# A vision kernel on eight cores: TensorE's blocks of code shifted, four loads moved between two stores, one sum pulled ahead

## The chip, the cores and the metric

The kernel runs on the 8 cores of one Trainium2 chip (two dies of four). Each core has TensorE (PE: matrix products; PEld: its weight loads), VectorE (DVE), ScalarE (ACT), GpSimd (POOL), and SyncE (SP), which here only issues DMAs. Each core takes 8 of 64 images and runs the same program; the cores don't talk to each other, but share the chip's memory. The metric is the device time of the slowest core in microseconds.

## The reference, cut to what matters

```python
h = tok(x)                                   # 36 patches of an image, 768 numbers each -> 256, + position
h = h + attn(layernorm(h))
h = h + ffn(layernorm(h))

# attn, 16 heads of 16, scores from a sum of five sines, not a softmax:
sim = q @ k.T / sqrt(16) / temp
scores = sum(alpha[f] * sin(2 * pi * sim / freq[f] + phi[f]) for f in range(5))
w = sigmoid(scores); w = w / (w.sum(-1) + 1e-10)
out = layernorm((w @ v) @ Wo.T + bo) * gamma + beta

# ffn, with two "butterfly" transforms of 10 stages over the 1024 hidden features:
y = butterfly(x @ W_exp + b_exp, up_weights)
y = gelu(y + up_bias)
y = butterfly(y, down_weights) @ W_con + b_con + down_bias
```

All is in fp32. A butterfly is linear, so the kernel folds it into the matrix beside it: `W_exp` with the up transform becomes `w_up`, and the down transform with `W_con` becomes `w_down`. Each fold goes in two halves (five stages each), with a transposition between them that is made by a store to DRAM and a load back.

## The kernel before, in words

The program is written by hand, engine by engine; the order on each engine is the order of its calls at the end of its function, and semaphores tie the engines together. A matrix product in fp32 shows as two rows of TensorE, each with a weight load.

TensorE's order: 8 products of zeros while nothing is loaded (`keep_clock`, L578); `tokens` (L390), 6 input pieces `front0` to `front5` of 4 rows each, with a wait for each piece; two layer-norm products; keys and queries of both head groups (`project`); `scores(0)` (L463; 32 products L475 and 8 products L484); `main_values(0)` (L513, 16 products), `rest_values` (L528), `scores(1)`, `main_values(1)`. Then it weaves the up fold (`fold_up_low`, L595, in two parts of 16 products), the sums over the five sines of each group (`accumulate(c)`, L501, c = 0 to 9) and the rest of the values, and does the first half of the down fold (L607). After the ten sums come the attention's products with the values (L540, L549), the bias fold (`fold_up_bias`, L627), the output projection (L570), the second half of the up fold (L617), the second half of the down fold (L607 again, behind a wait for `down_back`), and the two big layers (`hidden` L644, `contract` L650).

The sine chain: ACT, VectorE and POOL each make a part of the arguments, POOL rounds them (L999), VectorE takes the fraction (L1154), ACT the sine (L832), and TensorE sums it with its weight (L501) into a bank of PSUM that is held until the sigmoid. Between the steps, ACT and VectorE copy the folds' parts out of PSUM into `half_up` and `half_down` (`drain_up_low`, `drain_down_high`).

SP's order (L332 on): 15 loads one behind the other, then a wait until the first four parts of the up fold are copied, the first half of the up store (L360), a wait for the other four, the second half, a wait until both have landed, the four loads back (`w_exp<-up_scratch`, L363), four stores of the down half (L368), a wait until they have landed, and its four loads back (L372). POOL grows the butterfly factors (`grow`, L961) ahead of the sine chain (`up_low`, `down_high`, `up_high`) and behind it (`down_low`).

Of the kernel before, what the change touches and what calls it, by code (L numbers as in the profile page):

```python
# [23 lines left out]
P = 128  # L24
# [6 lines left out]
TT = 96  # L31
# [6 lines left out]
NF = len(FREQS)  # L38
# [4 lines left out]
HALF = 5  # L43
SPAN = 2 ** HALF
# [21 lines left out]
BANKS = 8  # L66
CLEARED = (1, 2, 3, 4)
FACTORS = sum(NB * 2 ** (r + 1) for r in range(HALF))
FACTOR_AT = [NB * (2 ** (r + 1) - 2) for r in range(HALF)]
# [42 lines left out]
def build(nc, t):  # L112
    turn = turn_order()
    with ExitStack() as ctx:
# [218 lines left out]
        def _(sp):  # L333
# [7 lines left out]
            load("wqk", w_attn[:, 0:2], t["wqk"])  # L341
            for h in ("up_low", "down_high", "up_high"):
                load(h, factors[h][:, :], t[h])
# [3 lines left out]
            load("w_con", w_con[:, :, :], t["w_con"])  # L347
            load("down_low", factors["down_low"][:, :], t["down_low"])
            load("bo", row_bo[:, :], t["rows"][2].partition_broadcast(TT))
            load("gamma", row_gamma[:, :], t["rows"][0].partition_broadcast(TT))  # L350

# [5 lines left out]
            for r in range(2):  # L357
                for g in range(DIAG):
                    wait_drained(sp, "fold", 0, r, g)
                sp.dma_start(up_slots[r], half_slots[:, r]).then_inc(up_stored, 16)  # L360
            sp.wait_ge(up_stored, 16 * 2)
            for g in range(DIAG):
# [23 lines left out]
        def _(pe):  # L386
# [3 lines left out]
            def tokens():  # L390

                tiles = [open_turn(pe, "tok", ek) for ek in range(EC)]
                for c in range(len(CHUNKS) - 1):
                    pe.wait_ge(loaded[f"front{c}"], 16)
                    for ek in range(EC):
                        for k in range(CHUNKS[c], CHUNKS[c + 1]):
                            ins = pe.matmul(tiles[ek][:, 0:TOKENS], w_tok[:, k, ek * P:(ek + 1) * P], xT[:, k, :],  # L397
                                            start=(k == 0), stop=(k == KC - 1))
                            if k == KC - 1:
                                close_turn(ins, "tok", ek)  # L400

            def token_means():
# [87 lines left out]
            def accumulate(c):  # L490
# [8 lines left out]
                for x in (0, 2, 1):  # L499
                    width = min(MAIN, COLS - x * MAIN)  # L500
                    ins = pe.matmul(held[hg][PART_BANK[x]][:, PART_AT[x]:PART_AT[x] + width],  # L501
                                    alpha_diag[:, hg, x * NF + f, :], n[:, c % NBUF, x * MAIN:x * MAIN + width],
                                    start=(f == 0 and x < 2), stop=(f == NF - 1), skip_group_check=True)
                ins.then_inc(acc_done, 1)
# [78 lines left out]

            def zero_rest_of_sums():

                free = held[0][0][:, ACC_AT[1]:]
                pe.matmul(free, zeros[:, 0:P], zeros[:, 0:512 - ACC_AT[1]], start=False, stop=True, skip_group_check=True)

# [87 lines left out]
            project("k", 1, 1)  # L676
            project("q", 0, 1)
            scores(0)
            pe.wait_ge(loaded["wvo"], 16)
# [3 lines left out]
            scores(1)  # L683
            main_values(1)
            pe.wait_ge(loaded["w_exp"], 16)
            pe.wait_ge(grow_step["up_low"], HALF)
            fold_up_low(0)
            main_values(2)
            accumulate(0)
            zero_rest_of_sums()  # L690
            main_values(3)
            accumulate(1)
            fold_up_low(1)
# [262 lines left out]
        def _(pool):  # L956
# [57 lines left out]
            for h in ("up_low", "down_high"):  # L1014
                for r in range(HALF):
                    grow(h, r)
            for r in range(HALF - 1):
                grow("up_high", r)
            pool.wait_ge(loaded["small"], 16)
# [9 lines left out]
            for hg in range(HG):  # L1029
                for q in range(QUADS):  # L1030
                    spread_vr(hg, q)
            for r in range(HALF):
                grow("down_low", r)
# [424 lines left out]
```

## Time and profile before

| what | value |
|---|---|
| median of 3 runs (lowest to highest) | 89.95 us (89.48 to 90.6) |
| the profiled execution | 89.32 us |
| its span, slowest of 8 cores (range) | 87.8 us (82.5 to 87.8) |
| busy on the slowest core | PE 75.9 (86%), DVE 50.8 (58%), ACT 45.0 (51%), POOL 29.5 (34%) |
| its chain of waits by engine | PE 60%, DMA 16%, issue 8%, DVE 7%, ACT 3% |
| bytes | 11.01 MB by DMA; HBM read 8.46 MB, written 2.40 MB |
| DMAs that the change moves | `f_up_high` and `f_down_low` 248.0 KB each, `row_bo` and `row_gamma` 96.0 KB each |

The span runs from the first to the last instruction of a core; the time of the execution holds 1.5 us more around it. In the chain of waits each piece is followed back to what released it, and "issue" is time in which the engine waited for nothing that the profile shows. A row of TensorE is one of the two passes of an fp32 product. DMA queues are told apart by their kind: `hardware_dynamic` carries data, `instruction` carries code for the engines.

### The profile page before, as it was taken

To read this page: it belongs to the slowest core of one execution; us is meant where nothing else is said; L and a number is where in the kernel's file an instruction comes from. 1 tells how busy PE (TensorE), PEld (TensorE's weight loads), DVE (VectorE), ACT (ScalarE), POOL (GpSimd) and SP (SyncE) were. 2 spreads that over 40 slices of the span, in tenths; PEclk is the share of its full clock that TensorE was granted. 3 is DMA by queue.
4 is the path that set the end of the run, shared out by engine and by line. 5 is a ranking of instruction groups with operands and counts; after the bars stand their busy time and mean duration, and the time that the engine had idled before them with its cause. 6 is when DMAs were issued, how large, how long until landed. Compare 5 with 4: busy or idle time off the path is not lost.

```text
span 87.8 us, 2600 instructions; the slowest of 8 cores (82.5 to 87.8 us)
## 1 busy us (share of the span) xinstructions
PE 75.9 (86%) x880; PEld 56.7 (65%) x880; DVE 50.8 (58%) x130; ACT 45.0 (51%) x98; POOL 29.5 (34%) x56
## 2 busy tenths in 40 slices
PE   2999997993994689999999994899978999999970
PEld 2986674770863448576788681578964786777640
DVE  4105965088883799897999875013988154222230
ACT  2406930576797586694969903102445977222200
POOL 6920001875378387778397100000300300000000
PEclk9999999999999999999999999659999999999999
DMA  0989999999710001959304999079602000000012
GB/s 10 256 156 276 300 285 290 394 359 323 223 33 7 7 0 58 166 87 141 43 0 116 232 236 366 15 188 188 115 0 2 7 0 0 0 0 0 0 67 67
DMA packets 6527, 11.01 MB, mean 125 GB/s; under 512 B 1716, under 2 KB 4980, under 8 KB 6004
## 3 DMA queue, kind: packets, MB, share of 16 engines
q1 hardware_dynamic: 6516, 10.86, 48.6%
q8 instruction: 7, 0.11, 0.6%
q14 instruction: 4, 0.03, 0.1%
HBM read 8.46 MB, written 2.40 MB: 124 GB/s over the span
## 4 chain that ended last, share of the span: by engine, by line
PE 60%; DMA 16%; issue 8%; DVE 7%; ACT 3%; SPq 1%; POOL 1%; DVEq 0%; ACTq 0%; POOLq 0%
PE bank L650 9%; DMA up_scratch<-half_up 9%; PE bank L644 9%; PE bank L397 9%; DMA w_exp<-up_scratch 6%; PE bank L581 5%; PE bank L570 4%; PE bank L501 3%; PE bank L475 3%; PE bank L595 2%; DVE rb L1078 2%; PE bank L528 2%; PE bank L513 2%; PE bank L607 2%; PE bank L388 2%
## 5 line engine op out<-in xcount | busy, mean ns | idle before, releaser
L501 PE MATMUL bank<-front,alpha_diag 128*128 128x288 f32 (+1 forms) x60 | 13.2, 369 | 0.0
L501 PEld LDWEIGHTS bank<-front,alpha_diag 128*128 128x128 f32 x60 | 9.4, 190 | 2.7 <-issue 1.0
L999 POOL TENSOR_SCALAR front<-u 128x648 f32<-128x648 f32 x10 | 8.7, 871 | 5.0 <-DVE u L1166 4.4
L1154 DVE SCALAR_TENSOR_TENSOR front<-front,u 128x648 f32<-128x648 f32 x10 | 9.3, 934 | 0.1
L644 PE MATMUL bank<-xnT,w_up 128*128 128x288 f32 x32 | 8.8, 409 | 0.0
L650 PE MATMUL bank<-gT,w_down 128*128 128x288 f32 x32 | 8.8, 411 | 0.0
L832 ACT ACTIVATE front<-front 128x648 f32<-128x648 f32 x10 | 7.3, 742 | 2.2 <-DVE front L1154 2.1
L959 POOL TENSOR_TENSOR rstd<-var,half_pow 96x3 f32<-96x3 f32 x2 | 1.7, 852 | 19.1 <-DVE var L1105 19.1
L397 PE MATMUL bank<-front 128*128 128x288 f32 x24 | 7.7, 476 | 0.0
L650 PEld LDWEIGHTS bank<-gT,w_down 128*128 128x128 f32 x32 | 5.9, 190 | 2.2 <-issue 0.7
L894 ACT ACTIVATE gT<-acc,hid_bias 128x288 f32<-128x288 f32 x8 | 4.0, 531 | 6.4 <-DVE acc L1139 6.4
L1139 DVE TENSOR_TENSOR acc<-bank,rb 128x288 f32<-128x288 f32 x8 | 3.5, 455 | 6.5 <-PE bank L644 6.3
L644 PEld LDWEIGHTS bank<-xnT,w_up 128*128 128x128 f32 x32 | 5.9, 190 | 1.9 <-issue 0.5
L397 PEld LDWEIGHTS bank<-front 128*128 128x128 f32 x24 | 5.3, 231 | 2.3 <-issue 0.9
L788 ACT ACTIVATE alpha_diag<-small 128x128 f32<-128x128 f32 x15 | 4.5, 388 | 4.1 <-DMA small<-in_small 4.1
L1166 DVE TENSOR_SCALAR u<-s,turns 128x288 f32<-128x288 f32 x10 | 5.7, 573 | 0.7 <-ACT s L812 0.7
L581 PE MATMUL bank<-zeros 128*128 128x128 f32 x20 | 4.5, 398 | 1.7 <-POOL zeros L1008 1.7
L990 POOL TENSOR_SCALAR u<-s,turns 128x72 f32<-128x72 f32 x10 | 5.4, 542 | 0.9
L581 PEld LDWEIGHTS bank<-zeros 128*128 128x128 f32 x20 | 4.2, 302 | 1.9 <-issue 1.7
L827 ACT ACTIVATE u<-s,turns 128x288 f32<-128x288 f32 x10 | 5.2, 525 | 0.1
L755 ACT ACTIVATE w_up<-bank 128x512 f32<-128x512 f32 x4 | 2.4, 597 | 5.3 <-PE bank L617 5.3
L475 PE MATMUL bank<-qm,kT 32*32 32x72 f32 x128 | 2.7, 222 | 2.8 <-ACT qm L778 1.5
(130 smaller groups left out, 136.8 us busy)
## 6 DMA issues: line engine op xcount, KB each, us to landing
front<-in_front SPq DMA_DIRECT2D x6, 272.0 KB, 6.4
w_exp<-in_w_exp SPq DMA_DIRECT2D x1, 1028.0 KB, 12.6
up_scratch<-half_up SPq DMA_DIRECT2D x2, 514.0 KB
w_exp<-up_scratch SPq DMA_DIRECT2D x4, 257.0 KB, 4.8
w_con<-in_w_con SPq DMA_DIRECT2D x1, 1024.0 KB, 15.5
down_scratch<-half_down SPq DMA_DIRECT2D x4, 256.0 KB, 5.9
w_con<-down_scratch SPq DMA_DIRECT2D x4, 256.0 KB, 4.9
w_attn<-in_wqk SPq DMA_DIRECT2D x1, 512.0 KB, 8.5
```

Of the source, the lines that this page charges most:

```text
L397: ins = pe.matmul(tiles[ek][:, 0:TOKENS], w_tok[:, k, ek * P:(ek + 1) * P], xT[:, k, :], start=(k == 0), stop=(k == KC - 1))
L475: ins = pe.matmul(out, kT[rows, hg, img * TOK:img * TOK + MAINK], qm[rows, hg, :, img * TOK:(img + 1) * TOK], start=True, stop=True, skip_ ...
L501: ins = pe.matmul(held[hg][PART_BANK[x]][:, PART_AT[x]:PART_AT[x] + width], alpha_diag[:, hg, x * NF + f, :], n[:, c % NBUF, x * MAIN:x * ...
L581: pe.matmul(banks[bank][:, 512 - cols:], zeros[:, 0:P], zeros[:, 0:cols], start=start, stop=True, skip_group_check=True)
L644: ins = pe.matmul(b[:, 0:TOKENS], w_up[:, k, m * P:(m + 1) * P], xnT1[:, k, :], start=(k == 0), stop=(k == EC - 1))
L650: ins = pe.matmul(y_tile(ek), w_down[:, m, ek * P:(ek + 1) * P], gT[:, m, :], start=(m == 0), stop=(m == NB - 1))
L827: act.activation(part(u[:, c % UBUF], 0), part(s[:, hg], 0), ACT.Identity, bias=turns[:, at:at + 1], scale=1.0 / FREQS[f]).then_inc(u_read ...
L832: act.activation(n[:, c % NBUF, :], n[:, c % NBUF, :], ACT.Sin, scale=-SIN_SCALE).then_inc(sin_ready, 1)
L990: pool.tensor_scalar(u[:, c % UBUF, 2 * MAIN:], s[:, hg, 2 * MAIN:], 1.0 / FREQS[f], turns[:, at:at + 1], ALU.mult, ALU.add).then_inc(u_re ...
L999: pool.tensor_scalar(n[:, c % NBUF, :], u[:, c % UBUF, :], 1.0, ROUND, ALU.mult, ALU.add).then_inc(rounded, 1)
L1154: dve.scalar_tensor_tensor(out=n[:, c % NBUF, :], in0=n[:, c % NBUF, :], scalar=ROUND, in1=u[:, c % UBUF, :], op0=ALU.subtract, op1=ALU.su ...
L1166: dve.tensor_scalar(part(u[:, c % UBUF], 1), part(s[:, hg], 1), 1.0 / FREQS[f], turns[:, at:at + 1], ALU.mult, ALU.add).then_inc(u_other_r ...
```

## The change

Four edits. In `tokens`, behind the second input piece, TensorE does 36 products of 32x32 zeros with 4 columns each (`spacers`). Of SP's loads, `up_high`, `down_low`, `bo` and `gamma` are issued between the two halves of the up store, no longer in the first burst; POOL grows `up_high` behind the sine chain. TensorE's `accumulate(0)` stands ahead of `fold_up_low(0)`, and `accumulate(1)` ahead of `main_values(3)`. The bank into which the first sum goes is cleared by one product of 512 zero columns ahead of `scores(0)`, in place of the one of 152 columns behind the first sum; so the first sum no longer opens that bank itself.

```diff
+SPACERS = 36
...
-            for h in ("up_low", "down_high", "up_high"):
+            for h in ("up_low", "down_high"):
                 load(h, factors[h][:, :], t[h])
...
-            load("down_low", factors["down_low"][:, :], t["down_low"])
-            load("bo", row_bo[:, :], t["rows"][2].partition_broadcast(TT))
-            load("gamma", row_gamma[:, :], t["rows"][0].partition_broadcast(TT))
...
                 sp.dma_start(up_slots[r], half_slots[:, r]).then_inc(up_stored, 16)
+                if r == 0:
+                    for h in ("up_high", "down_low"):
+                        load(h, factors[h][:, :], t[h])
+                    load("bo", row_bo[:, :], t["rows"][2].partition_broadcast(TT))
+                    load("gamma", row_gamma[:, :], t["rows"][0].partition_broadcast(TT))
...
+                    if c == 1:
+                        spacers()
...
-                                    start=(f == 0 and x < 2), stop=(f == NF - 1), skip_group_check=True)
+                                    start=(f == 0 and x < 2 and (hg, x) != (0, 0)), stop=(f == NF - 1),
+                                    skip_group_check=True)
...
+            def spacers():
+
+                for _ in range(SPACERS):
+                    pe.matmul(banks[BANKS - 1][0:SPAN, 512 - RESTK:], zeros[0:SPAN, 0:SPAN], zeros[0:SPAN, 0:RESTK],
+                              start=True, stop=True, skip_group_check=True)
...
+            keep_clock(1, cols=512, bank=BANKS - 2)
             scores(0)
...
             main_values(1)
+            accumulate(0)
             pe.wait_ge(loaded["w_exp"], 16)
             pe.wait_ge(grow_step["up_low"], HALF)
             fold_up_low(0)
             main_values(2)
-            accumulate(0)
-            zero_rest_of_sums()
+            accumulate(1)
             main_values(3)
-            accumulate(1)
             fold_up_low(1)
...
-            for r in range(HALF - 1):
-                grow("up_high", r)
...
                     spread_vr(hg, q)
+            for r in range(HALF - 1):
+                grow("up_high", r)
```

On TensorE, from the token stage to the scores, the order was (`zeros` is the tile of zeros, `front` the input, `hc` the centred tokens, `qm` and `kT` the queries and keys):

```order
L397 MATMUL bank<-front 128x288 x12
L581 MATMUL bank<-zeros 128x128
L408 MATMUL bank<-h,averages 128x288 x2
L581 MATMUL bank<-zeros 128x128
L458 MATMUL bank<-hc,w_attn 128x288
L423 MATMUL bank<-sq,averages 128x288 x2
L458 MATMUL bank<-hc,w_attn 128x288 x7
L475 MATMUL bank<-qm,kT 32x2x36 x32
```

and is now:

```order
L400 MATMUL bank<-front 128x288 x4
L593 MATMUL bank<-zeros 32x4 x36
L400 MATMUL bank<-front 128x288 x8
L587 MATMUL bank<-zeros 128x128
L413 MATMUL bank<-h,averages 128x288 x2
L587 MATMUL bank<-zeros 128x128
L463 MATMUL bank<-hc,w_attn 128x288
L428 MATMUL bank<-sq,averages 128x288 x2
L463 MATMUL bank<-hc,w_attn 128x288 x7
L587 MATMUL bank<-zeros 128x512
L480 MATMUL bank<-qm,kT 32x2x36 x32
```

The 36 small products stand between the second and the third input piece, and one wide product of zeros ahead of the scores; all that follows stands 37 products later in the program. On TensorE around the first part of the up fold (`accumulate` is the three products with `alpha_diag`) the order was

```order
L513 MATMUL bank<-w_attn,xnT 32x64 x16
L595 MATMUL bank<-w_exp,grown_up_low 32x257 x16
L513 MATMUL bank<-w_attn,xnT 32x64 x16
L501 MATMUL bank<-front,alpha_diag 128x288
L501 MATMUL bank<-front,alpha_diag 128x72
L501 MATMUL bank<-front,alpha_diag 128x288
L587 MATMUL bank<-zeros 128x152
L513 MATMUL bank<-w_attn,xnT 32x64 x16
```

and is now

```order
L519 MATMUL bank<-w_attn,xnT 32x64 x16
L506 MATMUL bank<-front,alpha_diag 128x288
L506 MATMUL bank<-front,alpha_diag 128x72
L506 MATMUL bank<-front,alpha_diag 128x288
L602 MATMUL bank<-w_exp,grown_up_low 32x257 x16
L519 MATMUL bank<-w_attn,xnT 32x64 x16
```

The first sum stands ahead of the fold, and the zero product behind it is gone. On SP, around the up store, there stands now

```order
L336 DMA w_con<-in_w_con 128x2048
L358 DMA up_scratch<-half_up 128x4x257
L336 DMA f_up_high<-in_up_high 128x496
L336 DMA f_down_low<-in_down_low 128x496
L336 DMA row_bo<-in_rows 96x256
L336 DMA row_gamma<-in_rows 96x256
L358 DMA up_scratch<-half_up 128x4x257
```

Before, the two halves of the up store stood in one row, and the four loads ahead of them, `f_up_high` behind `f_down_high` and the other three behind `w_con`.

## Rows read from the trace of the kernel before

**Rows 1.** Spans of the cores, with mean granted clock.

```profile
core 7: 87.8 us, clock 0.981
```

**Rows 2.** Chain of waits, core 7; columns: start us, us, what.

```profile
1.72 3.75 PE bank L581 x16
...
13.05 0.22 PE bank L581 x2
...
23.21 0.28 PE bank L484 x14
...
26.25 0.24 PE bank L475 x2
26.49 1.22 issue
27.71 1.20 PE bank L475 x62
...
30.95 0.43 issue
...
38.15 8.05 DMA up_scratch<-half_up
...
47.55 5.69 DMA w_exp<-up_scratch
...
54.20 0.98 issue
55.18 0.39 PE bank L627 x4
...
55.56 2.64 PE bank L570 x6
...
66.65 1.49 PE bank L607 x60
```

**Rows 3.** Timeline, TensorE, core 7, 20 to 32 us: start, us, work, [idle before].

```profile
22.01 1.20 PE L475 MATMUL bank<-qm,kT 32*32 32x72 f32 x64 [1.54 <-ACT qm L778]
...
27.71 1.20 PE L475 MATMUL bank<-qm,kT 32*32 32x72 f32 x62 [1.22 <-issue]
...
30.30 0.65 PE L595 MATMUL bank<-w_exp,grown_up_low 32*32 32x257 f32 x13 [0.67 <-ACT s L812]
```

**Rows 4.** DMA queues, windows 22.4-23.3, 23-25, 25-26.3, 52.5-54: packets, MB, share.

```profile
q14 instruction: 1, 0.01, 3.2%
...
q1 hardware_dynamic: 188, 0.22, 38.4%
...
q8 instruction: 1, 0.02, 5.2%
...
q8 instruction: 1, 0.02, 4.4%
```

**Rows 5.** Chain of waits, core 1.

```profile
37.26 6.91 DMA up_scratch<-half_up
...
62.80 1.48 PE bank L607 x61
```

**Rows 6.** Chain of waits, core 6.

```profile
38.28 8.27 DMA up_scratch<-half_up
...
56.16 1.47 PE bank L570 x6
...
65.59 1.49 PE bank L607 x61
```

**Rows 7.** Timeline, TensorE, token stage, core 3 and then core 6.

```profile
8.11 1.21 PE L397 MATMUL bank<-front 128*128 128x288 f32 x4 [1.08 <-DMA front<-in_front]
...
8.27 1.21 PE L397 MATMUL bank<-front 128*128 128x288 f32 x4 [0.38 <-DMA front<-in_front]
```

**Rows 8.** Timeline, VectorE, core 7.

```profile
37.21 0.76 DVE L1040 COPY half_up<-bank 128x257 f32<-128x257 f32 x2 [0.30 <-PE bank L595]
```

**Rows 9.** Timeline, SP's DMA issues, core 7.

```profile
6.34 0.67 SPq L335 DMA_DIRECT2D f_up_high<-in_up_high  x1
...
33.84 4.69 SPq L360 DMA_DIRECT2D up_scratch<-half_up  x2
```

**Rows 10.** Busy time by window, core 7; the last three: clock, DMA share, GB/s.

```profile
20.00:22.00 2.00, 0.47 (x2) 0.03 (x2) 1.78 (x5) 1.51 (x3) 1.01 (x4) 1.00 0.90 318
36.00:38.00 2.00, 2.00 (x40) 1.23 (x39) 1.70 (x5) 1.21 (x4) 1.80 (x3) 1.00 1.12 62
56.00:58.00 2.00, 2.00 (x6) 1.21 (x5) 0.00 (x0) 0.05 (x1) 0.00 (x0) 0.50 0.19 35
```

More of the change, by code:

```diff
@@ L582, in keep_clock @@
                               skip_group_check=True)
-            def zero_rest_of_sums():
-                free = held[0][0][:, ACC_AT[1]:]
-                pe.matmul(free, zeros[:, 0:P], zeros[:, 0:512 - ACC_AT[1]], start=False, stop=True, skip_group_check=True)
+            def spacers():
+                for _ in range(SPACERS):
+                    pe.matmul(banks[BANKS - 1][0:SPAN, 512 - RESTK:], zeros[0:SPAN, 0:SPAN], zeros[0:SPAN, 0:RESTK],
+                              start=True, stop=True, skip_group_check=True)
             def fold_up_low(r):
```

## The prediction, as it was put on record before the changed kernel ran

> **What bounds it now.** I read the spans first. The eight cores end between 82.5 and 87.8 us, and the metric is the slowest, core 7 [rows 1]. The profiled execution took 89.32 us, 1.5 over that span and 0.63 under the median of 89.95, so I make the sum on core 7's span and carry the difference to the median.
>
> Core 7's chain of waits [rows 2] has three kinds of pieces. TensorE works at the start and in the last 21.15 us (from 66.65 to 87.8), which the change leaves alone. In the middle stand two transfers in a row: the store of the half-folded up matrix (8.05 us) and its way back (5.69). Between them is time put down to nothing: 1.22 us at 26.49, 0.43 at 30.95, 0.98 at 54.20.
>
> What is that "issue" time? In the timeline TensorE does two rows of the second scores, stops, and does the other 62; the same code ran through at 22.01 [rows 3]. From that stop to the one inside L595 stand those 62 rows, 16 of L484, 32 of L513 (a product makes two) and 13 of L595: 123, each with a weight load, makes 246 instructions, and some ten semaphore waits bring it to about 256. So stops come every 256 instructions of 64 bytes, which is 16 KB. The trace has a queue of instruction packets, one of 0.02 MB just before the resumption at 27.71: one between 25 and 26.3, and from 23 to 25 only 188 packets of late input [rows 4]. I read the stops as TensorE waiting for its next block of code, whose packet went only when the inputs were done. The stop in L627 is three blocks after the one in L595 (about 1467 instructions into the program), and its packet went at 52.5 to 54, in the middle of the transfers [rows 4].
>
> The Trainium skill (Runtime: NRT & Kernel Launch, Instruction fetch mechanics) says that crossing a 16 KiB boundary costs one tail bump, "mostly hidden". By that rule the first part of the change would buy nothing. The trace disagrees with "hidden": 1.22 and 0.98 us idle [rows 2, 3]. What it would mean here if the idle pieces had another cause is rival E.
>
> Last, core 1 shows a second limit: its chain runs only through transfers, up store, down store, down return, and then the down fold L607. The up store landed at 44.17 (37.26+6.91) and the fold began at 62.80 [rows 5]: 18.6 us, whatever TensorE does. Core 6's landed at 46.55 and its fold began at 65.59 [rows 6]: 19.0, and that fold was set by TensorE, so the transfers need no more. This limit stands right under the slow cores.
>
> **The change, part by part** (core 7, core 6 beside it).
>
> 1. *36 zero products in the token stage.* Each is two rows and two loads, 144 instructions. The nearest row is the smallest product shown, L484 with 36 columns: 14 rows in 0.28 us, 20 ns each [rows 2], but those alternate between two places of the array, these hit one. Above stands the full zero product, L581, two rows in 0.22: 110 ns. I take 23 ns, near the row that it is like: 72 x 23 = 1.65 us; ends 1.4 and 7.9. Cover: the wait for the third input piece. On core 3 that is 1.08 us [rows 7], and its next piece is late too, so there the cost is near zero. On core 7 the first rows ran at half rate (16 rows of 128 columns in 3.75 us, 0.23 each against 0.11 later [rows 2], that is 1.2 against 2.4 GHz), so the second piece ended at about 8.5 and hardly any wait is left. The third begins at 10.15 and the 16 rows left take 16 x 0.24, against an end at 12.9 before: **+1.2**. Core 6, whose wait is 0.38 [rows 7] and whose later pieces come late: **+0.2**.
>
> 2. *The block ends move* by 144 instructions, and by 148 behind the one 128x512 product ahead of the scores. Core 7 idles there for 1.5 us until 22.01 [rows 3]; that product is two rows of 512 columns, 4 x 0.11 each, 0.9 us: hidden. The end that stood in the second scores now falls late in the first ones, the one in L595 late in the second scores, and the one in L627 between the two values products. What decides is when the block is asked for: before, the crossing that asks for it lay at the start of the scores (22 us); now it lies inside the zero products, near 10. I expect it to come in time: **-1.4** on core 7 (26.25 to 27.71), -1.3 on core 6. Later blocks have 3 us and more between request and need, and the stops in L595 (0.43) and L627 (0.98) go too.
>
> 3. *First sum ahead of the first up fold; the old zero product gone.* TensorE waited 0.67 us for ACT ahead of L595 [rows 3]; the first sum fills it, since its sine stands ahead of that very drain on ACT's queue. With the stop gone the second up fold comes some 1.9 us earlier against the scores. But the store waits for VectorE's copies, and VectorE had only 0.30 us of idle ahead of them [rows 8]: **-0.3**.
>
> 4. *Late loads moved.* 688 KB (248+248+96+96) leave the first burst, where nothing on the path waits for them, and stand on SP's queue between the two halves of the up store. One issue takes 0.67 us, so four take under 2.7, inside the 4.3 between the two stores (33.84 and 38.15) [rows 2, 9]. Their bytes come ahead of the second half. At the 318 GB/s of the input stage [rows 10] that is 2.15 us; below, nothing, since while the stores run the queue moves 62 GB/s with its engines busy [rows 10], so memory holds them up and loads could pass meanwhile. I take **+1.2**. `up_high` is now grown behind POOL's value spread; VectorE turns to its result only behind the value drain, which covers it: zero, and if that cover goes, VectorE's last growth and the division behind it wait.
>
> Sum on core 7: store issued at 38.15+1.2-1.4-0.3 = 37.65, landed 8.05+1.2 later = 46.9, fold 18.8 later (between 18.6 and 19.0) = 65.7, where 66.65 stood: span 86.85. Core 6: 46.54+0.2-1.3-0.3+1.2 = 46.35, fold at 65.15, below it. So TensorE's gains of 2 us and more in the middle are mostly not taken; the transfers bound everything. **86.85+1.5 = 88.3 on this execution, 88.9 on the median's scale.** Core 7 also lost 1.65 us to a stretch at a granted clock of 0.50 (55.56 to 66.65 is 11.1 us, core 6 needs 9.4) [rows 2, 6, 10], after TensorE had idled around 54. It will idle longer there now; by its up return at 46.9+7.04 = 53.9, L570 starts near 54.9, the fold at 64.3, or 65.95 with such a stretch: +0.25, inside the range.
>
> **Rivals.**
>
> *A, the sum: 88.9.* For: stops and waits all seen. Against: the store's delay is a guess between far ends.
>
> *B, the loads hide (0 for +1.2): 87.7.* For: the store's 8.05 us is far above the time of its bytes, and core 1's takes 6.91 [rows 5], so waiting in memory is what it does, and loads might cost none of it. Against: all eight cores add their loads at once.
>
> *C, the stop moves but stays: 90.7.* The early request could stand behind all input, as the one before did. The input ends 2 us earlier now, so code comes near 25.7 (27.71 less 2.0) where TensorE needs it at 24.1 (23.0+1.2, less a little), inside the first scores, ahead of the whole sine chain. Against it: another engine's block was served between 22.4 and 23.3 while 188 packets of input were still to come [rows 4], so the queue isn't strictly in order. The Trainium skill (DMA: Bandwidth & Descriptors, Queues, rings and completion order) has each DMA engine take turns between queue rows by packet; by it C could not be, and the packet that waited from 22 to 25 shows that turns are slow at least. Price: scores two 1.35 later instead of 0.2 earlier, and the sine chain 0.3 more: +1.8.
>
> *D, slower: the zero products are dear: 92 and more.* Place: token stage, all cores. If one place of the array can't take the next load before its product is through, a row costs far more than 23 ns. Each ns adds 0.07 us. It decides from (1.0+1.8)/72 = 39 ns more, 62 ns a row; the half rate of the first rows would double the price, were it still to hold there. Against: L475's 64 rows over four places took 1.20 us [rows 3], 75 ns a row on each place for 72 columns, little over the 62 that L581's 110 for 128 give by columns.
>
> *E, the idle pieces are not code: 92.0.* Then they stay with their instructions wherever these stand, and the second store is issued 1.2 - 0.3 later and lands 1.2 later still: 48.3, with TensorE's path to the fold behind it by all of 2.1. Against: the same two lines ran through elsewhere, and the packets [rows 3, 4].
>
> **Numbers.** A 0.45, B 0.22, C 0.15, D 0.13, E 0.05. About 2% (1.8 us: under 88.15 or over 91.75) can be told from no change. Faster: most of B and four tenths of A, 0.37. Slower: half of D, most of E and a little of C, 0.14. Within: 0.49. Likeliest time 88.9; the range 87.0 to 91.2 takes in B's lower side and C, and leaves out D and E.
>
> **What would show it.** No idle piece at L480 and L634 of the changed kernel put down to issue; an instruction packet between 11 and 22 us; the token rows ending 1.2 us later on core 7 and not at all on core 3; the second store issued near 37.7 and landed 9 us later; TensorE waiting at the bias fold for the up return, 2 us and not 0.6. Wrong if a stop stands in the first scores (C), if the products take over 3 us (D), or if the fold is no longer set by transfers.

## The result, and the profile after

| | before | changed |
|---|---|---|
| comparable runs, first chip | 89.95 us (median of the 3 shown before) | 91.89 and 92.09 us |
| ratio to before | | 1.025, 95% interval 1.013 to 1.038 |
| the same pair on a second chip (run e19_changed_again) | 87.49 us | 91.19 us, ratio 1.043, interval 1.037 to 1.049 |
| slowest core's span in the profile | 87.8 us (core 7) | 90.3 us (core 1) |

The forecast was 88.9 us, within 87.0 to 91.2. All times and ratios here are of comparable executions, in which neither die ran longer than the other at a lower clock and which lie within 1.5% of the fastest of their kernel; where too few were left for an interval, the single times stand. The spans of the cores with their mean granted clock, which for before are one line in [rows 1] (range 82.5 to 87.8):

```profile
core 0: 89.3 us, clock 0.981
core 1: 90.3 us, clock 0.962
core 2: 88.2 us, clock 0.981
core 3: 84.0 us, clock 1.000
core 4: 86.5 us, clock 1.000
core 5: 89.6 us, clock 0.962
core 6: 89.4 us, clock 0.981
core 7: 87.8 us, clock 0.981
```

Core 7, on which the sum was made, has just the span that it had. The others have moved past it: core 1 from 84.0 to 90.3. Its chain of waits (start us, us, what), to be held against [rows 2] and [rows 5]:

```profile
5.48 2.86 PE bank L400 x8
8.34 2.37 PE bank L593 x72
10.71 5.74 PE bank L400 x16
...
39.17 9.31 DMA up_scratch<-half_up
...
60.67 6.15 DMA w_con<-down_scratch
66.82 0.82 issue
67.64 1.82 PE bank L614 x61
69.47 3.44 PE bank L651 x8
```

Three things are longer. The 72 rows of zeros (L593) took 2.37 us, and the 16 token rows behind them 5.74 us, 0.36 each. The store took 9.31 us where 6.91 stood in [rows 5]. And at the end the fold and the first rows of the big layer ran slowly: 1.82 us for the fold, where [rows 5] has 1.48. In sum core 1 is 6.3 us longer: the second store is issued 1.9 later, takes 2.4 more, the way from its landing to the fold 0.5 more, and the end 1.5 more. Busy time by window of core 1 and then of core 0 (behind the window: us, busy time of PE, PEld, DVE, ACT, POOL, each with its instructions; then granted clock, DMA share, GB/s) shows why the token rows were slow:

```profile
9.00:10.00 1.00, 1.00 (x36) 1.00 (x35) 1.00 (x1) 1.00 (x5) 0.00 (x0) 1.00 0.96 279
10.00:11.00 1.00, 1.00 (x24) 0.98 (x22) 1.00 (x2) 1.00 (x5) 0.00 (x0) 0.81 1.17 328
11.00:12.00 1.00, 1.00 (x3) 0.71 (x3) 0.71 (x9) 0.52 (x2) 0.00 (x0) 0.50 0.78 214
...
10.00:11.00 1.00, 1.00 (x9) 0.82 (x7) 1.00 (x1) 1.00 (x5) 0.00 (x0) 1.00 1.03 306
11.00:12.00 1.00, 1.00 (x6) 0.79 (x5) 0.71 (x7) 0.81 (x3) 0.00 (x0) 1.00 0.97 275
```

The granted clock of core 1 fell to 0.50, 1.2 GHz, right behind the zero products and was back at about 14 us. It did so on cores 1, 2, 5 and 7, whose last token row starts at 16.05 to 16.42 us (where tokens "end" below, that start is meant); on cores 0, 3, 4 and 6 it stayed at 2.4 GHz and they end at 13.35 to 13.90. The four that fell are those whose first token rows had been slowest, so that the zeros began at 8.27 us or later, against 7.79 or earlier on the others. TensorE shows as busy all through the zeros (1.00 of 1.00 us), and the granted clock fell all the same. The Trainium skill (TensorE: Matmul & The Clock Gate, Part 1, What's actually happening) puts it as "activity releases the throttle". In this trace the throttle came back, 0.50 from 11 us on, behind a stretch that the profile shows without a gap.

What was to be gained in the middle came. TensorE's timeline, core 7 (start us, us, work, [idle before]), where [rows 3] has the stops:

```profile
25.75 1.20 PE L480 MATMUL bank<-qm,kT 32*32 32x72 f32 x64 [0.69 <-ACT qm L785]
...
29.78 1.22 PE L480 MATMUL bank<-qm,kT 32*32 32x72 f32 x64
...
33.61 0.71 PE L602 MATMUL bank<-w_exp,grown_up_low 32*32 32x257 f32 x32
...
56.21 0.62 PE L634 MATMUL bank<-diag_up,w_exp 128*1 128x128 f32 x16 [0.88 <-DMA w_exp<-up_scratch]
```

Both scores, the up fold and the bias fold run in one piece. The block of code needed at about 26.7 went out as a packet at 15.07 ("packed" below). From the first scores to the second up store it is 13.76 us (25.75 to 39.51) where it was 16.14 (22.01 to 38.15).

The second store, though, landed at 47.96 to 48.62 us on six cores, where before the latest was 46.54, and not only on those that issued it late. Core 0 issued it at 36.98, 0.76 earlier than before, and it took 10.98 us instead of 7.03. Core 0's TensorE at the way back, and its clock just behind:

```profile
56.41 0.62 PE L634 MATMUL bank<-diag_up,w_exp 128*1 128x128 f32 x16 [3.60 <-DMA w_exp<-up_scratch]
56.96 2.60 PE L576 MATMUL bank<-w_attn,oT 128*96 128x256 f32 x6
```

```profile
56.00:58.00 2.00, 1.59 (x19) 1.11 (x20) 0.00 (x0) 0.38 (x1) 0.00 (x0) 0.82 0.27 111
58.00:60.00 2.00, 2.00 (x8) 1.43 (x7) 0.00 (x0) 0.00 (x0) 0.00 (x0) 0.50 0.19 62
```

TensorE idled 3.60 us and then ran at half clock: six rows of L576 took 2.60 us, where a core that kept its clock took 1.47 [rows 6]. From there to the down fold it is 11.2 us (56.96 to 68.20) instead of 9.4. New stops appeared in the middle of the first down fold: 0.78 us on core 4, 1.08 on core 3 and the longest on core 5:

```profile
40.45 0.76 PE bank L614 x33
41.21 2.73 issue
43.94 0.72 PE bank L614 x31
```

Its block was asked for at 34.7 us, 0.9 ahead of the core's first store half and the late loads behind it, and was packed only at 41.7. Behind the stop this core's clock read 0.50 from 46 to 48 us.

### The profile page after: what moved, and what is told of

Its sections match the earlier page's. It is cut to its first block, busy times and chain, and to the rows that moved or that the text cites. A ratio compares the mean times of both kernels' runs of the same rounds, so it can differ in the third digit from the quotient of the medians.

```text
span 90.3 us, 2744 instructions; the slowest of 8 cores (84.0 to 90.3 us)
## 1 busy us (share of the span) xinstructions
PE 79.0 (88%) x952; PEld 59.4 (66%) x952; DVE 49.0 (54%) x130; ACT 45.0 (50%) x98; POOL 31.9 (35%) x56
## 4 chain that ended last, share of the span: by engine, by line
PE 50%; DMA 25%; ACT 6%; issue 5%; SPq 5%; DVE 5%; POOL 1%; DVEq 0%; ACTq 0%; POOLq 0%
DMA up_scratch<-half_up 10%; PE bank L651 10%; PE bank L400 10%; PE bank L657 9%; DMA down_scratch<-half_down 8%; DMA w_con<-down_scratch 7%; PE bank L587 4%; PE bank L506 3%; PE bank L593 3%; DVE rb L1085 2%; PE bank L614 2%; SPq L366 2%; PE bank L602 2%; SPq L371 2%; PE bank L413 1%
## 5 line engine op out<-in xcount | busy, mean ns | idle before, releaser
L506 PE MATMUL bank<-front,alpha_diag 128*128 128x288 f32 (+1 forms) x60 | 13.5, 372 | 0.8 <-ACT front L839 0.6
L651 PE MATMUL bank<-xnT,w_up 128*128 128x288 f32 x32 | 10.2, 458 | 0.0
L997 POOL TENSOR_SCALAR u<-s,turns 128x72 f32<-128x72 f32 x10 | 8.5, 854 | 1.1 <-ACT s L817 0.2
L400 PE MATMUL bank<-front 128*128 128x288 f32 x24 | 8.9, 537 | 0.0
L651 PEld LDWEIGHTS bank<-xnT,w_up 128*128 128x128 f32 x32 | 6.8, 218 | 2.7 <-issue 0.8
L1006 POOL TENSOR_SCALAR front<-u 128x648 f32<-128x648 f32 x10 | 7.4, 743 | 1.0 <-ACT u L834 0.3
L400 PEld LDWEIGHTS bank<-front 128*128 128x128 f32 x24 | 6.2, 268 | 2.0
L587 PE MATMUL bank<-zeros 128*128 128x128 f32 (+1 forms) x22 | 5.5, 416 | 1.7 <-POOL zeros L1015 1.7
L966 POOL TENSOR_TENSOR rstd<-var,half_pow 96x3 f32<-96x3 f32 x2 | 1.7, 850 | 15.1 <-DVE var L1112 15.1
L463 PE MATMUL bank<-hc,w_attn 128*128 128x288 f32 x16 | 4.3, 411 | 0.6 <-DVE hc L1076 0.6
L1173 DVE TENSOR_SCALAR u<-s,turns 128x288 f32<-128x288 f32 x10 | 4.1, 409 | 0.7 <-ACT s L819 0.7
```

The source lines that it names most:

```text
L463: ins = pe.matmul(b[:, 0:TOKENS], w_attn[:, wi, k, hg * P:(hg + 1) * P], hc[:, k, :], start=(k == 0), stop=(k == EC - 1))
L587: pe.matmul(banks[bank][:, 512 - cols:], zeros[:, 0:P], zeros[:, 0:cols], start=start, stop=True, skip_group_check=True)
L651: ins = pe.matmul(b[:, 0:TOKENS], w_up[:, k, m * P:(m + 1) * P], xnT1[:, k, :], start=(k == 0), stop=(k == EC - 1))
L997: pool.tensor_scalar(u[:, c % UBUF, 2 * MAIN:], s[:, hg, 2 * MAIN:], 1.0 / FREQS[f], turns[:, at:at + 1], ALU.mult, ALU.add).then_inc(u_re ...
L1006: pool.tensor_scalar(n[:, c % NBUF, :], u[:, c % UBUF, :], 1.0, ROUND, ALU.mult, ALU.add).then_inc(rounded, 1)
```

## The experiments

Each kernel is the kernel before with the edit named, unless it says otherwise. Ratios are to the kernel before on the same chip, with the 95% interval. "L" numbers in the rows are those of the kernel named.

### Each part alone

**e1_products_only** adds the 36 zero products, nothing else.

> The kernel before with the 36 zero products alone. Theory 1 (the products cost more than the stops that they remove): the 72 rows take 2.37 us at 33 ns each, and on the cores whose first rows ran longest at half rate the granted clock falls to 0.50 from about 11 to 14 us, so the token stage ends 1.3 us later than before on the others and 3.5 us later on those; the stop in the second scores (1.2 us) is gone. The second up store is issued 0 to 2 us later than before and the whole takes 90 to 91.5 us where the kernel before takes 90. Rival (the products pay for themselves, and what made the changed kernel slow is the four loads): no stop, no fall of the clock that matters, 88.5 to 89.5.

Measured: 87.69 to 88.06 us against 86.44 to 87.67; ratio 1.008 (1.001 to 1.016). Cores 1, 4 and 7 fell to half clock, tokens ending at 16.07 to 16.29, and have spans of 86.3 to 86.5; the five others end them at 13.5 to 14.1 and have 83.6 to 84.2. The stops of before are gone; core 3 alone has one of 0.78 us, elsewhere in the second scores. So shift and cost nearly cancel, the cost a little ahead. Where the clock fell, 2.5 us of the delay is the clock's. The place of the clock was as theory 1 said, the time below its range: it had been made from the first chip's 90 us.

**e2_loads_only** moves the four loads (and POOL's growth of `up_high`).

> The kernel before with the late loads moved between the two halves of the up store (and the up_high growth behind the value spread), nothing else. Theory 1 (the loads hold up the store): the second half, issued at the same time as before, lands 2 to 4 us later, where 5.5 to 8.3 us stood 8 to 11 us stand, and the whole takes 92 to 93.5 us. Since the input ends earlier, the code for the second scores also comes some 1.5 us earlier, which gives a part back. Rival (the loads pass while the store waits in memory): the store takes as long as before, and the whole is 88.5 to 89.5.

Measured: 89.58 to 89.84 us, ratio 1.022 (1.014 to 1.029): theory 1, again with the absolute times shifted by the chip. The store took 7.3 to 10.4 us. On core 3, the slowest, TensorE waits for the way back, and its clock falls while it does:

```profile
54.10 1.03 PE L629 MATMUL bank<-diag_up,w_exp 128*1 128x128 f32 x16 [2.75 <-DMA w_exp<-up_scratch]
55.06 2.88 PE L572 MATMUL bank<-w_attn,oT 128*96 128x256 f32 x6
```

```profile
52.00:54.00 2.00, 0.00 (x0) 0.00 (x0) 0.54 (x2) 0.00 (x0) 0.00 (x0) 0.78 0.97 389
54.00:56.00 2.00, 1.90 (x18) 1.10 (x19) 0.00 (x0) 0.38 (x1) 0.00 (x0) 0.50 0.30 123
```

So the late transfer is paid twice, as the wait and as the slow rows behind it. The landings of neighbouring cores are close here: 46.24 and 46.21, 45.96 and 45.92, 44.36 and 44.85, 44.95 and 44.27. The Trainium skill (HBM Reference, Specifications) has two cores share the memory of one domain. Landings in pairs would fit that, but in the changed kernel cores 2 and 3 landed at 48.62 and 44.26, and no run here isolates it.

**e3_sum_only** moves the first two sums and the zero product.

> The kernel before with the first sum ahead of the first up fold, the second ahead of the last rest product, and the bank cleared ahead of the scores; no zero products in the token stage, loads in the first burst. Theory 1: harmless, the stops stay at about their places and the second store is issued 0 to 0.5 us earlier: 89.3 to 90.3 us. Rival (the wide zero product or the early sum delays something on the path): 90.8 or more.

Measured: 86.73 to 87.92 us (11 runs), ratio 0.9955 (0.991 to 1.000). Harmless, as expected.

**e19_changed_again** is the whole change on a second chip, the one of e17 and e18 below.

> The changed kernel itself, beside the other two on one chip, so that the whole change stands against its parts. If the parts add up (products +0.8%, loads +2.2%, first sum -0.45%): 1.025 of the kernel before. If they aggravate each other: 1.035 or more.

Measured 1.043 (1.037 to 1.049). The parts alone make 1.008 + 0.022 - 0.0045, that is 1.026. That is the 1.025 of the first chip, and less than the 1.043 here; but the parts were run on another chip than this one, on which loads without products (e10 below) cost 1.042 too. So that the parts aggravate each other is not shown. In its trace the second store lands at 46.4 to 48.4 us on all cores, whether it was issued at 37.0 or at 41.0. The six cores that kept the clock in the token stage issue it first (37.0 to 38.0), wait for the way back and need 10.4 to 11.3 us from the first output product to the down fold; the other two, and all cores of e1, need 9.4 to 9.6.

### What the loads cost, and where they would not

**e10_loads_behind** issues them behind the second half of the store: `if r == 1:` in place of `if r == 0:` in e2.

> The kernel before with the late loads issued right behind the second half of the up store (r == 1 instead of r == 0 in run e2), nothing else. Theory 1a (each queue works its descriptors in order, so the loads cost only what stands ahead of the second half): the second half lands as without them, 4.5 to 6.5 us after its issue, and the time is 87.3 to 88. Theory 1b (the loads take memory time from the store wherever they stand, 5.5 MB over all cores beside 8 MB of store): it lands 2 to 4 us later as in e2, 89.5.

Measured: 89.79 to 90.84 us, ratio 1.042 (1.031 to 1.053). The second half took 6.8 to 9.6 us with nothing of the loads ahead of it (core 4: 8.84), where it takes 5.5 to 8.3 in the kernel before and 4.2 to 6.2 in e1. Theory 1a falls: the loads need not stand ahead of the store to hold it up.

**e7_loads_in_gap** has the early sum, no products, and

```diff
+            sp.wait_ge(loaded["w_con"], 16)
+            (the four loads)
             for r in range(2):
```

> First sum early, no zero products in the token stage, and the four late loads issued when w_con has landed (about 25 us), while the DMA engines would idle until 32, instead of between the halves of the up store. Theory 1 (the loads cost because they stand among the store's packets): the second half takes 4.5 to 6.5 us again as without them; the input ends 2 us earlier, so the stop in the second scores is shorter; time 86 to 87.5. Rival (moving them out of the first burst costs by itself, by the up_high growth behind the value spread for example): 88.5 or more, with VectorE or POOL behind L623 late.

Measured: 86.62 to 87.24 us, ratio 1.004 (0.998 to 1.009). At 25 us, with the DMA engines idle until the store, loads and early sum together cost under 1%, where the loads behind the store (e10) cost 4.2% on the same chip; and the same late growth on POOL is in it: that is cleared too. The second half of the store took 5.7 to 7.7 us, more than the 4.5 to 6.5 expected. The mean clock is 0.996 or more on all cores. The gain that the shorter input was to bring is small: the stop in the second scores is left on core 2 alone, 0.50 us, where it was up to 1.6 before, but the next one, in the up fold, grew from at most 0.7 us to 0.5 to 1.9 on five cores.

**e16_two_rows_late** moves only `bo` and `gamma`, 192 of the 688 KB.

> The kernel before with only bo and gamma (192 of the 688 KB) issued between the halves of the store. If the cost goes by bytes, 0.28 of 2.2%: 87.9 us against 87.5. If it goes by the presence of any load there, 89 or more.

Measured: ratio 1.004 (0.994 to 1.014). It goes with "by bytes" (1.006) and against "any load there" (1.017 or more), but no cost at all lies in the interval too.

**e5_no_products** is the changed kernel without the products.

> The changed kernel without the 36 zero products (loads and first sum as in it). With the first sum worth -0.2 us and the loads +2.2 by themselves: 89 to 90 us, the store landing 8 to 10 us after its issue. If loads and products aggravate each other, it is nearer to the kernel before, under 88.5.

Two comparable runs, 90.64 and 91.23 us, where the kernel before has one, 86.03. Both lie above all 11 executions of the kernel before on that chip (86.03 to 89.47), so loads and sum cost time without any product; how much, one comparable run doesn't tell. The second store is issued at 35.2 to 37.1 us, earlier than in the changed kernel (36.5 to 39.9), and takes 8.7 to 11.1 us, so that it lands at 45.0 to 46.8: the earlier issue was mostly lost again in the transfer. **e4_no_loads**, the changed kernel without the loads at the store, gave no comparable run and settles nothing; e1, which has no early sum, stands in for it.

> The changed kernel with the four late loads back in the first burst and the up_high growth back ahead of the sine chain. Theory 1 (loads and products both cost): the up store again takes 6 to 8.5 us, the fall of the clock at 11 to 14 us stays on some cores, and the whole takes 90 to 91 us. If the loads were the whole loss, 88 to 89; if the products were, about 92 as the changed kernel.

**e15_after_gap**, the changed kernel with the loads in the gap, gave one:

> The changed kernel with the late loads issued in the idle gap at 25 us instead of between the halves of the store. If the loads at the store are +2 of the change's price and the products +0.6 to 1: 87.5 to 88.5 us, the store landing 5 to 7 us after its issue. If it is the interplay of products and early sum that costs (run e4 was not clear): 89.5 or more.

89.57 us, against 88.11 to 89.13 for before on that chip: 1.01, between the two cases. One run carries no verdict.

### What makes the clock fall

**e8_dense_products** puts the 36 products on the whole array: `zeros[:, 0:P]` as weights instead of `zeros[0:SPAN, 0:SPAN]`, still 4 columns.

> The kernel before with 36 zero products at the same place, but on all of the array (128x128 weights, 4 columns as before). Theory 1 (the small quarter of the array is what lets the clock fall): the granted clock stays 1.00 at 10 to 14 us on all cores; the rows cost between 33 and 110 ns. Rival (few columns are what lets it fall, whatever the weights): the clock falls on as many cores as with 32x32, or more. Time 88 to 91 in both cases.

Measured: 98.22 to 99.44 us, ratio 1.14. Windows of core 1, at full and at half clock:

```profile
8.00:10.00 2.00, 2.00 (x20) 2.00 (x20) 1.89 (x7) 2.00 (x8) 0.00 (x0) 1.00 0.95 322
14.00:16.00 2.00, 2.00 (x11) 2.00 (x11) 0.00 (x0) 0.00 (x0) 1.61 (x4) 0.50 1.10 352
```

The clock fell on all eight cores, in the middle of the products and to beyond their end. So it doesn't hang on the small corner of the array: it happened with 128x128 weights as well, though the stretch is also far longer here, 10.4 to 13.0 us instead of 2.4. A row costs 100 ns at full clock and 182 at half, against 33 for the 32x32 one with as many columns: its time goes with the weights. The Trainium skill (TensorE: Matmul & The Clock Gate, LDWEIGHTS (loading the stationary operand)) has a load's time go with the number of weight columns, P / 1.2 ns. By that an estimate is 107 ns for 128 columns and 27 for 32; the rows took 100 and 33.

**e12_half** has 18 products at the place of the 36.

> The kernel before with 18 zero products in the token stage instead of 36. What lets the clock fall: if it is the length of the thin stretch (1.2 us instead of 2.4), the granted clock stays at 1.00 from 9 to 14 us on all cores and the token stage ends 0 to 0.3 us later than before; if any thin stretch behind a late rise of the clock does it, the clock falls on the cores whose first rows were slow, for about as long as in run e1. The blocks' ends shift by 72: the stop at the bias fold then lies between the two values products, and by what 40 instructions did in run e6 it stays or grows: 87 to 90 us.

Two comparable runs, both 87.81. The clock stays at 1.00 through the token stage on all cores, and the tokens end at 12.19 to 13.07 us: half the rows at the same place left it alone. Cores 3 and 5 began them at 8.09 and 8.10 us. With 36 products (the changed kernel, e1, e4, e15, e19) the clock fell on every core that began them at 8.06 or later and on none that began at 7.94 or earlier. So a late start alone doesn't do it, as far as two cores of one execution show. The stop at the bias fold shrank to 0.3 us on three cores; that part of the expectation was wrong. The one at 24 to 26 us stayed on four cores, with 0.7 to 2.1.

### What the shift of the blocks is worth

The block that the scores need is asked for when TensorE crosses the end before it. **e6_fill_idle** (early sum, 10 products behind the means, where TensorE waits) and **e9_spread** (no other edit; 9 products in place of 3 of the first 8 wide ones, 5 and 10 around the means, 12 ahead of the scores) try to have the shift without its cost.

> The kernel with the first sum early (run e3) and 10 of the zero products, behind the layer-norm means, where TensorE waits 0.7 us for the centred tokens at 14.2 to 15.1 us. Theory 1 (the shift of the code's blocks is good, the place and number of the products were bad): 20 rows at 33 ns are 0.66 us and lie in the wait, the clock stays at 1.00, the end inside the second scores moves 40 instructions forward into the token rest's products and its block is asked for at 17.3 us instead of 22, so the 0.5 to 2.5 us stop is gone; the other stops too. Spans 82 to 84, time 84 to 85.5 against 87.3 to 87.7 for e3 and before. Rival (the block is served only once the input is in, however early it is asked for): the stop stays, at about 25.5 us, and the time is as e3's.

> The kernel before with the same 36 zero products, so the same shift of 144 instructions, but where TensorE waits anyway: 9 in place of 3 of the first 8 wide ones, 5 and 10 around the layer-norm means, 12 ahead of the scores. Theory 1 (the shift is worth something, what ate it was the 2.4 us in the token stage and the fall of the clock there): the tokens end at 12.1 to 12.8 us as before, no stop in the second scores and at the bias fold, spans 82 to 83.5 and 84.5 to 85.5 us against 87.5 for before. Rival 1 (the shift itself is worth nothing, since transfers bound the end): 87 to 87.5. Rival 2 (thin products at the start let the clock come up later or fall again at 14 us): token stage 1 us longer or more on some cores, 87 to 89.

e6: 89.29 to 90.03 us, ratio 1.037 (1.026 to 1.047). e9: 87.43 to 88.13 us, with 86.03 the one comparable run of before. Neither delayed the tokens, as meant, and both missed. A row from core 4 of e9 and one from core 6 of e6 (TensorE's timeline):

```profile
25.85 0.46 PE L485 MATMUL bank<-qT,k_rest 128*32 128x36 f32 x11 [2.72 <-issue]
```

```profile
54.76 0.68 PE L389 MATMUL bank<-small,ao 100*128 100x100 f32 x4 [3.22 <-issue]
```

The stops are there again, at other places, and longer. The packets of TensorE's code, over all eight cores, tell when a block comes. No packet tells when it was asked for: that is the time at which TensorE crosses the end before, by the count of instructions.

| kernel | asked for | packed | needed | idle |
|---|---|---|---|---|
| before | 21.5 to 22.5 | 24.0 to 25.8 | by 25 | 0.3 to 1.6 |
| e6 | 17.1 to 18.0 | 19.6 to 23.5 | by 24 | 0 to 1.9 |
| e9 | 14.8 to 15.5 | 19.6 to 23.5 | by 23 | 0 to 2.7 |
| e12 | 13 to 15 | 17.8 to 23.4 | by 23 | 0 to 2.1 |
| e13 | 13.2 to 14.4 | 17.6 to 22.4 | by 23.5 | 0 to 0.9 |
| changed, e1 | 9.2 to 10.6 | 13.1 to 15.1 | by 24 | 0 |

Asked for at 10, it comes some 4 us later; asked for at 15, up to 8.7 later, behind the two matrices' loads. In between the spread is wide, as e12 and e13 show. The same at the end that the bias fold meets: asked for at 38.8 to 41.5 us it was packed at 39.3 to 42.5 (e1), long ahead of its use at 50; in e6, asked for at 40.9 to 45.1, when the store is landing and the way back is next, at 47.3 to 53.2, with 0.4 to 3.5 us of idle. As these rows have it, a shift pays when it carries each request out ahead of a heap of transfers, and harms when it carries one under it.

**e13_front** asks as early as idle places allow: 30 zero products in place of all 8 wide ones at the very start, 4 behind the tokens, 10 behind the means.

> The kernel before with 30 zero products in place of the first 8 wide ones, 4 behind the tokens and 10 behind the means: a net shift of 124 to 144 instructions, with none in the token stage and none ahead of the scores. The code block of the first scores is then asked for at about 12.5 us, between run e9 (15 us, served at 19.6 to 23.5, a stop of 0 to 3 us) and run e1 (10 us, served at 14). Theory 1 (it takes a request by about 12 to be in time): served by 20, no stop in the first scores, spans 82 to 83.5, 84.5 to 85.5 us. Rival 1: served at 19 to 23.5 as in e9, 87.5 to 88. Rival 2 (TensorE thin at the start keeps its low clock for longer): the token stage ends 1 us or more later on most cores, 87.5 or more.

Measured: 87.08 to 88.33 us against 88.11 to 89.13, ratio **0.980** (0.971 to 0.988). Core 7's start:

```profile
1.73 3.33 PE L588 MATMUL bank<-zeros 32*32 32x4 f32 x60 [1.73 <-POOL zeros L1018]
4.99 8.10 PE L398 MATMUL bank<-front 128*128 128x288 f32 x24
```

The 60 thin rows took 3.33 us, 55 ns each, where 33 stood later on: first rows run slower, these too. Rival 2 came true in part: the tokens end at 12.7 to 13.9 us, where the kernel before ends them at 12.0 to 13.1. The trace's first record of a full clock comes at 8.3 to 11.1 us here, against 4.5 to 7.9 on the six cores of before that have one. And yet it is faster than before. The stops are shorter: at most 0.9 us at the first scores, 1.1 at the second, 0.6 in the sums and 0.2 at the end, where before had up to 1.6 at the second scores and 2.1 at the bias fold. That they are the gain is the likely reading; the granted clock was also 1.00 on nearly all cores to the end, and no run parts the two. On another chip:

> The kernel of run e13 once more, on the chip and against the runs that the next two share. If its gain is the stops that are gone: 0.975 to 0.985 of the kernel before again.

**e18_front_again**: ratio 0.989 (0.985 to 0.994), 86.35 to 86.64 us against 86.9 to 87.7. The sign holds, the size is about half.

> Run e13's kernel with the first sum early. With the stops gone the second store is the earlier by what the sum takes from VectorE's wait, 0.3 us; worth what it was alone (0.9955 of before): 0.0 to 0.5 us better than e13's kernel. Rival: by the four further instructions of the wide product a block's end falls where it is late, and it is worse than e13's.

**e17_front_sum**: ratio 0.995 (0.992 to 0.999), 86.89 us against e18's 86.47: the rival, the early sum adds nothing and may take something.

**e11_spread_gap** joins e9's products, the early sum and the loads in the gap.

> All parts of the change, each put where it costs nothing: the zero products as in e9, the late loads in the idle gap of the DMA engines at 25 us as in e7, the first sum early. Theory 1: as e9 or 0 to 0.5 us better, 84 to 85.5. Rival (with the input shorter and the code early, the second up store of all cores comes at the same time and lands later): as e9 or up to 1 us worse.

88.56 to 89.80 us: worse than e9. Its core 0 has the first sum early, at 29.4 us, and the last only at 51.2, where other cores have it at 46.6 to 49.7. Between them its first down fold stops for 2.49 us: its block was packed at 38.7, with the store under way.

## Why the prediction missed, point by point

**The code blocks: right where it looked.** The reading of the idle pieces as missing code holds: the packets stand where it said, the stops went from L480 and L634, and e6 and e9 moved them to other places. Rivals C and E did not happen. It missed the stops in the first down fold: "3 us and more between request and need" was not enough on core 5, where the block was packed 7 us after its request. Together with the first sum this step gave 2.38 us on core 7 where -1.4 and -0.3 stood.

**Step 1, the zero products: mis-sized, and its risk put in the wrong place.** 1.65 us was forecast for the 72 rows and 2.37 measured, 33 ns a row instead of 23. That alone was inside the ends given. What no term held was the clock: +1.2 was forecast for core 7's tokens, +3.73 came (12.65 to 16.38), of which 1.9 is the 16 rows behind, 5.77 us instead of 3.84. Core 3, forecast "near zero", paid 1.30, which is the 2.37 less its wait of 1.08. Rival D named "dear products, over 3 us" and a row's price; the mechanism was another one, the products' effect on the rows behind them.

**Step 4, the loads: the term that decided.** +1.2 us was taken between 0 and 2.15. The store became longer by 0.83 on core 7, less than forecast for the core that was worked out, but by 3.9 on cores 0 and 4, 2.7 on core 6 and 2.4 on core 1. The upper end took the loads at the rate of the input stage, where all cores load and nothing is stored. Beside the stores core 0's DMA engines were busy throughout (share 0.92 to 1.16) and moved 273, 204, 71 and 57 GB/s in the four windows of 2 us from 34 to 42. The against-line "all eight cores add their loads at once" was written into rival B and given no price. e2, e10 and e7 show the term: it goes by the time at which the loads run and not by their order on the queue, 2.2% and 4.2% at the store against under 1% in the gap. Of the bytes e16 shows only that 192 KB cost too little to be told from nothing.

**The clock behind a wait.** The forecast saw that TensorE would idle longer at the way back, and gave it +0.25. On core 0 it idled 3.60 us and lost 1.8 to the clock from there to the down fold. On core 1 TensorE waited 1.95 us ahead of the down fold, for the down half's way back, and the end behind it took 22.7 us instead of 21.15, with a granted clock of 0.50 from 70 to 72 us:

```profile
70.00:72.00 2.00, 2.00 (x6) 1.39 (x5) 0.17 (x1) 1.98 (x5) 0.00 (x0) 0.50 0.00 0
```

That is the slowest core's last 1.5 us.

**Which core sets the end.** The sum was made on core 7 and core 6. For core 7 the store's issue was forecast at 37.65 and stood at 39.51, its landing at 46.9 and 48.39, the fold at 65.7 and 66.75, and the 18.8 us from landing to fold held (18.36 on core 7, 19.16 on core 1). But the metric is the slowest of eight. A cost that falls on some cores (the clock in the token stage) and one that falls on all (the longer store) move the slowest core by both, and core 1 got both: 4.0 us on its tokens, 4.3 on its landing.

**What stays open.** Whether the core's own DMA engines or the memory that the cores share holds up the store is not settled; the pairs in e2 are a hint at the memory, cores 2 and 3 of the changed kernel speak against it. Why the whole costs 2.5% on one chip and 4.3% on the other isn't either; the intervals just overlap. And whether the products and the early sum together, without the loads at the store, are harmful stays open, as e4 and e15 left one comparable run between them.

## What to carry to other kernels

Where code comes in blocks over the same engines as data, ask for each stop when its block was requested and what was being transferred then: shifting instructions pays if the request gets out ahead of the transfers, and should be laid where the engine idles anyway, in e13 mostly at the start. Loads that nobody waits for yet belong into a gap of the DMA engines of all cores; beside a store that is waited for they cost its delay, and the clock that TensorE loses while it waits. And work a change out on every core: the slowest one after it need not be the slowest one before.

## What the runs showed of the hardware that was not expected

- The granted clock fell to 0.50 behind stretches in which TensorE shows as fully busy. In the runs above 72 rows of 4 columns ended so on two to five cores of eight with 32x32 weights (2.4 us), and on all eight with 128x128 weights (10.4 to 13.0 us).
- The first rows of a program run slower: 0.23 us for a 128-column row of zeros and 0.11 later [rows 2]; 55 ns for a thin row in e13 and 33 in e1. The windows show a granted clock of 1.00 there (2 to 4 us, core 7), but the trace's records of the clock begin only at 7.9 us on that core, 8.3 in e13, so this 1.00 is no measurement.
- The time of a 4-column row goes with its weights: 33 ns for 32 weight columns, 100 for 128, at full clock.
- A block of TensorE's code follows its request by 0.5 to 1.6 us around 40 us in e1, by some 4 in the first burst, and by some 9 under the stores and their way back (e6).
